# Mixer units that alternate between the two tiles of a pair, y in PSUM, output products ahead of the gate projection

### What is the reference?

```python
h = token_mixer(x)                        # state-space sums over 64 terms, 2048 tokens x 512
proj = h @ W_in.T                         # hidden (4096 wide), gate (4096), B, C, dt
hidden = silu(conv4(proj_hidden))         # causal convolution over 4 tokens
M = (C B^T) * exp(segment sums of A*dt)   # per head, in chunks of 64 tokens
Yd = M @ (hidden * dt)
y = (Yd + state_terms + D * hidden) * silu(gate)
h = layernorm(h + (norm_w * y * rsqrt(mean(y*y) + eps)) @ W_out.T)
h = layernorm(h + (silu(h @ w_gate.T) * (h @ w_up.T)) @ w_down.T)
```

### What was edited?

In the mixer, units now alternate between the two tiles of a pair: unit k is tile k % 2 of the pair and block k % 8 // 2. The output products of a block can so be made in halves of 12, two steps of 12 for each odd unit, three and four steps later, and they stand between the transposes and the gate projection. y is one PSUM bank in place of two SBUF buffers; the gate projection has one bank in place of two; the parts of y lie in a ring of four units (ys). ScalarE's copy of y moves to the end of the step of unit k - 1, VectorE's residue follows its product at once, and the square stays a step later. Three slots hold the split weights, four the parameters. The loop of 8 units is written out in full on every engine. In the last feed-forward steps the statistics, roots and normalizing of the output norm are placed inside the steps, in groups of one block each, and the separate phase is gone. In the token phase the negation of half of x moves from GpSimd to ScalarE.

```diff
+            act.wait_ge(s_inx, 16)
+            nc.scalar.activation(x[64:128], x[64:128], ACT.Copy, scale=-1.0).then_inc(s_negx, 1)
...
-            pool.wait_ge(s_inx, 16)
-            nc.gpsimd.tensor_scalar(x[64:128], x[64:128], -1.0, None, ALU.mult).then_inc(s_negx, 1)
-            pool.wait_ge(s_negx, 1)
...
+            pool.wait_ge(s_negx, 1)
             product(0)
...
+        PAIR = 2 * NT
+        PAIRS = NJ // 2
+        WSLOTS = 3
-        whi = sb("whi", [P, 2, 2 * E], F32R)
-        wlo = sb("wlo", [P, 2, 2 * E], F32R)
-        par = sb("par_j", [P, 2, NPAR])
+        whi = sb("whi", [P, WSLOTS, 2 * E], F32R)
+        wlo = sb("wlo", [P, WSLOTS, 2 * E], F32R)
+        par = sb("par_j", [P, 4, NPAR])
+        two = lambda x: x.rearrange("p (m n) -> p m n", m=2)
+        wohi = [two(g.w2hi[:, 0:2 * E]), sb("wohi1", [P, 2, E], F32R)]
+        wolo = [two(g.w2lo[:, 0:2 * E]), sb("wolo1", [P, 2, E], F32R)]
...
-        y = sb("y", [P, 2, TBW])
-        ye = [sb(f"ye{i}", [P, NT, TBW], F32R) for i in range(2)]
-        yo = [sb(f"yo{i}", [P, 2, TBW], F32R) for i in range(2)]
+        ys = [sb(f"ys{i}", [P, 4, TBW], F32R) for i in range(2)]
         sq = sb("sq", [P, TBW])
         ph = [bank(f"ph{i}") for i in range(2)]
-        pg = [bank(f"pg{i}") for i in range(2)]
+        pg = bank("pg")
         trY = ctx.enter_context(nc.psum_tensor("trY", [P, 2, TBW], F32))
         tr = trY[:, 0, :]
+        y = bank("y")
...
+        half = lambda x, q: x.rearrange("p (c q l) -> p q c l", c=CP, q=2)[:, q]
+
+        def unit(k):
+
+            return k // PAIR * 2 + k % 2, k % PAIR // 2
+
+        def there(k):
+            return 0 <= k < UNITS
+
+        def products(k):
+
+            odd, first = (k - 4, 2) if k % 2 else (k - 3, 0)
+            if not there(odd):
+                return []
+            return [(odd, CP * (odd // 2) + m, CP * unit(odd)[1] + m, m) for m in (first, first + 1)]
+
+        def split_at(k):
+
+            if k % PAIR == 3:
+                return k // PAIR * 2 + 2
+            if k % PAIR == PAIR - 1:
+                return k // PAIR * 2 + 3
...
+            for k in range(UNITS + 2):
+                v, u = k - 1, k - 2
+                if there(k):
+                    j, pair = unit(k)[0], k // PAIR
+                    act.wait_ge(s["Ah"], k + 1)
+                    wait(act, s["conv"], 3 * k)
+                    wait(act, s["hs"], k)
+                    act.wait_ge(s["par"], j + 1)
+                    nc.scalar.activation(flat(cv[:]), ph[k % 2][:], ACT.Identity, bias=par[:, j % 4, 4:5],
+                                         scale=par[:, j % 4, 3:4]).then_inc(s["cv0"], 1)
+                if there(u):
+                    act.wait_ge(s["ylo"], u + 1)
+                    wait(act, s["sqa"], u)
+                    nc.scalar.activation(sq[:], y[:], ACT.Square).then_inc(s["sq"], 1)
+                if there(k):
+                    if k == 0:
+                        split_w(1)
+                    if split_at(k) < NJ:
+                        wait(act, s["Ag"], k)
+                        wait(act, s["y"], 3 * (k - 3))
+                        split_w(split_at(k))
+                    if k % PAIR < 2:
+                        tile = k % PAIR
+                        act.wait_ge(s["wo"], pair * 16 + 16)
+                        wait(act, s["po"], PAIR * 2 * (pair - 1))
+                        act.wait_ge(s["par"], 2 * pair + tile + 1)
+                        nc.scalar.activation(wohi[pair % 2][:, tile], wost[:, tile], ACT.Copy,
+                                             scale=par[:, j % 4, 5:6]).then_inc(s["wohi"], 1)
+                    act.wait_ge(s["conv"], 3 * k + 3)
+                    wait(act, s["tr"], k - 1)
+                    wait(act, s["y"], 3 * k - 3)
+                    nc.scalar.activation(hs[:, k % 2, :], flat(cv[:]), ACT.Silu).then_inc(s["hs"], 1)
+                    act.wait_ge(s["Ag"], k + 1)
+                    nc.scalar.activation(sg[:, k % 2, :], pg[:], ACT.Silu).then_inc(s["sg"], 1)
+                if there(v):
+                    act.wait_ge(s["y"], 3 * v + 3)
+                    wait(act, s["po"], CP * ((v - 4) // 2 + 1))
+                    nc.scalar.activation(ys[0][:, v % 4], y[:], ACT.Copy).then_inc(s["yhi"], 1)
...
+            def accumulate(odd, at, n, m):
+                dve.wait_ge(s["po"], at + 1)
+                wait(dve, s["acc"], at - 15)
+                tt(g.acc[:, n, :], g.acc[:, n, :], po[m % 2][:], ALU.add).then_inc(s["acc"], 1)
+
+            for k in range(UNITS + 4):
                 v = k - 1
+                sums = products(k)
+                if there(v):
+                    j, tb = unit(v)
+                    scales = dtz[:, j // 2 % 2, j % 2, :, tb, :]
+                    dve.wait_ge(s["dtz"], 32 * (j // 2) + 32)
+                    wait(dve, s["Z"], v)
+                    nc.vector.tensor_copy(one[:, :, 0], scales[:, 1]).then_inc(s["one"], 1)
+                    dve.wait_ge(s[f"dec{v % 2}"], 32 * (v // 2) + 32)
+                    wait(dve, s["M"], v)
+                    dve.wait_ge(s["one"], v + 1)
                     nc.vector.tensor_tensor_scan(Z[:].rearrange("p h c l -> p (h c l)"), dec[:, v % 2, :],
                                                  one[:].rearrange("p n l -> p (n l)"), 0.0, ALU.mult, ALU.add).then_inc(s["Z"], 1)
+                    dve.wait_ge(s["tr"], v + 1)
+                    wait(dve, s["Y"], v - 1)
                     tt(Hdt[:, v % 2], tr.rearrange("p (c h d) -> p c h d", c=CP, h=2),
+                       scales[:, 0].rearrange("p (h c) -> p c h", h=2).unsqueeze(3).to_broadcast([P, CP, 2, HD]),
                        ALU.mult).then_inc(s["Hdt"], 1)
+                if there(k):
+                    j = unit(k)[0]
+                    dve.wait_ge(s["cv0"], k + 1)
                     projected = ph[k % 2][:].rearrange("p (c h) -> p c h", c=2)
                     for tap in range(3):
                         late = 3 - tap
                         if tap:
+                            dve.wait_ge(s["conv"], 3 * k + tap)
+                        stt(cv[:, :, late:], projected[:, :, 0:H - late], par[:, j % 4, tap:tap + 1], cv[:, :, late:],
                             ALU.mult, ALU.add).then_inc(s["conv"], 1)
+                    if k % PAIR < 2:
+                        pair, tile = k // PAIR, k % PAIR
+                        dve.wait_ge(s["wohi"], 2 * pair + tile + 1)
+                        stt(wolo[pair % 2][:, tile], wost[:, tile], par[:, j % 4, 5:6], wohi[pair % 2][:, tile].bitcast(F32),
+                            ALU.mult, ALU.subtract).then_inc(s["wolo"], 1)
+                for one_sum in sums:
+                    accumulate(*one_sum)
+                if there(v):
+                    j = unit(v)[0]
+                    dve.wait_ge(s["Y"], v + 1)
+                    wait(dve, s["yhi"], v)
+                    wait(dve, s["sq"], v)
+                    wait(dve, s["ylo"], v)
                     for q in range(2):
+                        stt(half(y[:], q), half(hs[:, v % 2, :], q), par[:, j % 4, 6:7],
                             trY[:, q, 0:CP * CHUNK].rearrange("p (c l) -> p c l", c=CP), ALU.mult, ALU.add).then_inc(s["y"], 1)
+                    dve.wait_ge(s["sg"], v + 1)
+                    dve.wait_ge(s["y"], 3 * v + 2)
+                    tt(y[:], y[:], sg[:, v % 2, :], ALU.mult).then_inc(s["y"], 1)
+                if there(v):
+                    dve.wait_ge(s["yhi"], v + 1)
+                    wait(dve, s["po"], CP * ((v - 4) // 2 + 1))
+                    tt(ys[1][:, v % 4], y[:], ys[0][:, v % 4].bitcast(F32), ALU.subtract).then_inc(s["ylo"], 1)
...
+            for k in range(UNITS + 4):
                 v = k - 1
+                if there(k):
+                    if k % PAIR < 2:
+                        pe.wait_ge(s["whi"], unit(k)[0] + 1)
+                        pe.wait_ge(s["wlo"], unit(k)[0] + 1)
+                    wait(pe, s["conv"], 3 * k - 3)
+                    project(k, 0, ph[k % 2][:]).then_inc(s["Ah"], 1)
+                if there(v):
+                    pe.wait_ge(s["hs"], v + 1)
+                    wait(pe, s["Hdt"], v)
+                    wait(pe, s["y"], 3 * v - 1)
                     for c in range(CP):
                         mm = nc.tensor.transpose(tr[:, P * c:P * c + P], hs[:, v % 2, P * c:P * c + P], g.ident[:])
                     mm.then_inc(s["tr"], 1)
+                for odd, at, n, m in products(k):
+                    pair = odd // PAIR
+                    pe.wait_ge(s["yhi"], odd + 1)
+                    pe.wait_ge(s["ylo"], odd + 1)
+                    pe.wait_ge(s["wohi"], pair * 2 + 2)
+                    pe.wait_ge(s["wolo"], pair * 2 + 2)
+                    wait(pe, s["acc"], at - 1)
+                    cols = slice(P * m, P * m + P)
+                    for tile in range(2):
+                        for a, b in ((0, wohi), (1, wohi), (0, wolo)):
```

(194 more changed lines are left out.)

139 lines of the change are left out of this document (12 added, 127 removed).

### What did one profiled run look like?

One profiled execution on the slowest core, in us unless ns is written; L12 is line 12 of the kernel. 1 busy time (PEld: TensorE's weight loads), 2 busy tenths in 40 slices (PEclk: granted clock), 3 DMA queues, 4 the chain that ended last, 5 costly groups with the idle time before them and its releaser, 6 DMA issues. The chain is left out here.

```text
span 2108.9 us, 36569 instructions
## 1 busy us (share of the span) xinstructions
PE 1902.3 (90%) x12980; PEld 1505.6 (71%) x12980; DVE 1469.0 (70%) x2185; ACT 668.8 (32%) x1114; POOL 604.7 (29%) x395
## 2 busy tenths in 40 slices
PE   0687999999999999999999999999779999999995
PEld 0456777777777777777777777777568888888884
DVE  8867887887888888878878878878643333333335
ACT  1755332332333333323323323323241122112222
POOL 6841332332333323333423323333420000000000
PEclk9999999999999999999999999999779999999998
DMA  1512111111111111111101111110010011000002
GB/s 40 136 39 72 61 48 36 45 61 31 50 51 40 50 31 55 51 36 55 51 31 53 53 33 48 57 35 26 11 36 25 21 30 30 20 20 20 30 1 80
DMA packets 51891, 89.59 MB, mean 42 GB/s; under 512 B 15744, under 2 KB 16640, under 8 KB 51712
## 3 DMA queue, kind: packets, MB, share of 16 engines
q1 hardware_dynamic: 51840, 88.90, 13.6%
HBM read 74.72 MB, written 5.77 MB: 38 GB/s over the span
## 5 line engine op out<-in xcount | busy, mean ns | idle before, releaser
L896 POOL TENSOR_TENSOR M<-Z,G 128x512 f32<-128x512 f32 x128 | 164.5, 1285 | 865.3 <-DVE Z L831 865.3
L850 DVE SCALAR_TENSOR_TENSOR cv<-ph,par_j,cv 128x506 f32<-128x506 f32 (+2 forms) x384 | 285.2, 743 | 14.2 <-ACT cv L791 5.1
L875 DVE TENSOR_TENSOR acc<-acc,po 128x512 f32<-128x512 f32 x256 | 171.7, 686 | 121.8 <-PE po L959 121.8
L804 ACT ACTIVATE hs<-cv 128x512 f32<-128x512 f32 x128 | 81.0, 633 | 441.8 <-DVE cv L850 441.8
L420 PE MATMUL pg<-hhi,whi 128*128 128x512 f32 x512 | 211.7, 413 | 0.0
L420 PE MATMUL ph<-hhi,whi 128*128 128x512 f32 x512 | 207.6, 406 | 3.7 <-DVE wlo L815 3.7
L1245 DVE TENSOR_TENSOR f_y<-f_sg,f_pu 128x512 f32<-128x512 f32 x64 | 44.0, 688 | 234.8 <-PE f_pu L420 234.8
L791 ACT ACTIVATE cv<-ph,par_j 128x512 f32<-128x512 f32 x128 | 98.5, 770 | 328.7 <-PE ph L420 328.7
L959 PE MATMUL po<-w2hi,ye 128*128 128x512 f32 x512 | 174.6, 422 | 30.7 <-DVE acc L875 29.3
L420 PE MATMUL ph<-hhi,wlo 128*128 128x512 f32 x512 | 201.1, 393 | 0.0
L420 PE MATMUL ph<-hlo,whi 128*128 128x512 f32 x512 | 200.8, 392 | 0.0
(11 more groups left out here) (220 smaller groups left out, 4104.1 us busy)
## 6 DMA issues: line engine op xcount, KB each, us to landing
dec<-decay SPq DMA_DIRECT2D x256, 128.0 KB, 2.8
stage<-in_w_mix SPq DMA_DIRECT2D x32, 516.0 KB, 4.1
Vs<-V SPq DMA_DIRECT2D x64, 128.0 KB, 2.3
wost<-in_w_out SPq DMA_DIRECT2D x16, 512.0 KB, 4.8
stage<-in_w_ffn SPq DMA_DIRECT2D x16, 512.0 KB, 3.5
f_wost<-in_w_down SPq DMA_DIRECT2D x8, 512.0 KB, 3.5
out<-acc SPq DMA_DIRECT2D x4, 1024.0 KB, 4.2
x<-in_x SPq DMA_DIRECT2D x1, 1024.0 KB, 5.3
```

The lines of the kernel that those rows point to most:

```text
L804: nc.scalar.activation(hs[:, k % 2, :], flat(cv[:]), ACT.Silu).then_inc(s["hs"], 1)
L850: stt(cv[:, :, late:], projected[:, :, 0:H - late], par[:, k // NT, tap:tap + 1], cv[:, :, late:], ALU.mult, ALU.add).then_inc(s["conv"], 1)
L875: tt(g.acc[:, n, :], g.acc[:, n, :], po[n % 2][:], ALU.add).then_inc(s["acc"], 1)
L896: tt(M[:], Z[:], g.G[:, CP * (v % NT):CP * (v % NT) + CP, :].unsqueeze(1).to_broadcast([P, 2, CP, CHUNK]), ALU.mult).then_inc(s["M"], 1)
```

### How long did it take before?

| | us |
|---|---|
| median of 3 runs | 2111.09 (2110.36 to 2113.32) |
| profiled execution | 2111.01, span 2108.9 |
| PE busy | 1902.3 (90%) |
| DVE busy | 1469.0 (70%) |
| ACT busy, POOL busy | 668.8, 604.7 |
| waits of PE, 300 to 1490 us: for DVE acc, for POOL M, for DVE y | 27.4, 19.4, 6.8 |
| DVE acc (x256), one | 0.686 |
| DVE y minus yhi, mean of one (300 to 1490 us) | 1.445 to 1.477 |
| ACT copy of y (yhi), one | 0.63 |
| DVE start to start of two groups of statistics at the end | 4.4 (2085.05 to 2089.45) |

### What did the forecast say?

The prediction took TensorE to bound the mixer. From 2,111 us it took off 65 in the mixer, 15 at the end and 1 for the negation, giving 2,030 us; predicted 2,031 us, range 2,014 to 2,060.

### What happened to the run time?

The edit saved 4.6% of the run time.

The kernel takes 2014.28 us (median of 4, 2012.66 to 2015.24) against 2110.73 us before on the same chip: a ratio of 0.954, 95% interval 0.952 to 0.956, 96 us less. The forecast was 2,031 us, 80 us less.

The account below looks back on a forecast made before the run.

Parts of the forecast that it names:

- TensorE bounds the mixer, 12.85 and 6.63 us a unit: Mixer: TensorE sets the pace, 12.85 us for a unit with all 24 output products, 6.63 us for one without.
- Some 89 us are waits; as fill, drain and small waits stay, I expect 65 back: Mixer: of its 1,309 us, some 89 are waits, restarts and loop ends beyond 1,220 us of TensorE work; 65 return.
- The loop ends: Mixer loop: its ends were counted with waits and restarts in the some 89 us lost, without a size of their own.
- VectorE needs 8.5 us, with a slack of about 1 us: Mixer, each even unit after the change: VectorE needs 8.5 us against TensorE's 9.5, so TensorE stays the limit.
- Y in PSUM should save 0.8 us on the residue: Mixer, VectorE: y minus yhi takes 1.52 us, products on SBUF and PSUM 0.69, so y in PSUM saves 0.8.
- The change puts the products where VectorE has time to drain both banks: Mixer: 24 products spread over two units, placed so VectorE can empty both po banks; 9.5 us of TensorE every unit.
- The end gives 15 us: After the last sum: three of four 4.4 us statistics groups move under feed-forward matmuls, last store shorter; 15 us less.
- Moving the negation brings 0 to 2 us: Token stage: moving the negation saves 0 to 2 us, entered in the sum as 1 us.
- The adverse case: Mixer: VectorE waits for copy, square, residue in turn, PSUM writes cost more; 10.5 us a unit, kernel 2,130; slower: 0.04.

### Why the prediction had the direction right and the size of the mixer wrong

The forecast was 2,031 us, 80 us less; measured are 2014.28 us, 96 us less, which is the lower end of its range (2,014 to 2,060). Between the two profiled spans lie 98.0 us: 2.3 ahead of the mixer (forecast 0 to 2), 83.7 in it (forecast 65) and 12.0 behind it (forecast 15).

**Main cause of the gain.** In the mixer TensorE waited for VectorE. TensorE's own work is 76.2 us for eight units; before they took 81.64 us, and after they take 76.27. VectorE was late in the units without products, where it ran without a recorded wait and needed 7.16 to 7.82 us and TensorE needs 6.7. What made it late is its residue y minus yhi (the low part of y, which the output products read): with two operands in SBUF it took 1.42 to 1.52 us in place of 0.69, because it started while a GpSimd instruction ran and ended 0.55 us after that one. With y in PSUM and the old order kept, the residue took 0.68 us, eight units 76.6 us, and the kernel 2031.94 us, 79 us less. That run also has one bank for the gate projection and a later square, which were not tried alone; but with y left in SBUF and the residue merely moved away from GpSimd's M, the units without products fell to the same 6.76 us. The even order is the other cure: with it kept and the residue held up to 1.07 us, the kernel took 2015.96 us, and eight units 76.27 us. Whether it is enough at the full 1.42 us wasn't run. The two gains overlap almost wholly and can't be added.

**"TensorE bounds the mixer, 12.85 and 6.63 us a unit."** Half right: it holds for the floor and not for the kernel before, and the reading was a poor sample. The floor taken from it, 64 units of 6.63 us and 64 of 12.43, which is 1,220 us, is right within 1% (1,229 measured). But 6.63 us was the one unit without products that TensorE paced. The next three took 6.91, 7.82 and 7.16 us, and the first one with products 14.55 us, and VectorE has no recorded wait between 1021.4 and 1056.6 us. Eight consecutive units would have shown that.

**"Some 89 us are waits; as fill, drain and small waits stay, I expect 65 back."** This is the term that failed: the share of the waits that comes back. The mixer took 1,312.8 us before, 93 above the floor, and 1,229.0 after, 9 above it, so 84 us came back. The discount of 24 us for fill, drain and small waits was not read from any row. The first and the last pass, fill and drain, became 8.5 us shorter themselves; in an order where VectorE has 1.11 us to spare in every unit no small wait was left, and TensorE idles 6 us in 1,229. The loop ends named among the losses cost nothing: with the loop written out and no other change the kernel took 2110.39 us against 2110.87.

**"VectorE needs 8.5 us, with a slack of about 1 us."** Right: VectorE is busy 7.7 us a unit and waits 0.67 us for ScalarE's copy, a wait that the forecast put at 0.9, 8.35 us together; 1.11 us of idle time is left. But the same average, 8.4 us before, hid that VectorE set the pace in the units without products.

**"Y in PSUM should save 0.8 us on the residue."** The size is right (1.52 to 0.69 us), the reason incomplete. It is not PSUM as such: with y back in SBUF in the new order the residue took 0.693 us and the kernel 2014.28 us, since it runs when GpSimd rests. And with y in PSUM a residue wholly inside a GpSimd instruction took 0.68 us. In these runs it was slow only with the two together, both operands in SBUF and GpSimd running. With y in SBUF and the residue merely moved behind the convolution, it took 0.68 us with GpSimd at rest and 2.83 us behind a GpSimd instruction of 2.39 us, and ended 0.56 us after it. The Trainium skill states this rule ("SBUF — State Buffer", section "Who interferes with whom"): a VectorE instruction with two inputs in SBUF contends with a GpSimd instruction that reads SBUF. It calls the port pair that the two share an exclusive lock, and says that the order of issue decides which of them is blocked. The traces agree: each time the residue started second, and ended 0.55 us after GpSimd's instruction.

That last move alone brought nothing in time (2110.00 us): the units without products fell to 6.76 us, but the products of a step wait for the residue itself, and the units with them rose to between 12.8 and 15.4 us. A freed VectorE pays only if what TensorE waits for doesn't come later by it.

**"The change puts the products where VectorE has time to drain both banks."** The drain works, but the place is not what pays. With the twelve products back at the end of the step the pace was 76.21 us for eight units and the kernel took 2017.98 us, 4 us more, from fill and drain. In the new place the even halves are needed, though: with 24 products in every second step there, TensorE waited 166 us for banks, its granted clock fell to half after the longer gaps so that the same matmuls were busy 98 us more, and the kernel took 2278.90 us.

**"The end gives 15 us."** The term is right, its sum not: from the last sum's end to the span's end it was 24.1 us and is 8.9 us, 15.3 less (2084.73 to 2108.9, and 2002.05 to 2010.9). But between the end of the mixer and the last sum it takes 3.3 us more (589.2 us for 585.9). Just ahead of the last products VectorE is busy without a pause (4.26 of 4.3 us), and its residue comes only behind sums and statistics, at 1993.25 us, so the products start later. TensorE of the kernel after, and its windows:

```profile
1994.04 1.09 PE L1391 MATMUL f_po<-w2hi,f_ye 128*128 128x512 f32 x2 [4.36 <-issue]
```

```profile
1989.70:1994.00 4.30, 0.00 (x0) 0.00 (x0) 4.26 (x13) 0.63 (x2) 0.00 (x0) 1.00 0.00 0
1994.10:1997.40 3.30, 3.30 (x8) 2.62 (x9) 1.32 (x6) 3.30 (x6) 0.00 (x0) 0.51 0.01 4
```

They wait 4.36 us where it was 1.43, and after this rest they run at a granted clock of 0.51 for 3.3 us, the 1.2 GHz level, where after 1.43 us of rest it had stayed at 1.00. Their first pairs take 1.05 to 1.09 us and not 0.61. By these rows the longer rest costs 2.9 us and the clock some 1.7 (an estimate), so 1.3 us came back elsewhere between the mixer and the last sum, which was not followed up. Net, the part behind the mixer gave 12.0 us.

**"Moving the negation brings 0 to 2 us."** The mixer starts 2.3 us sooner. In the profiles it starts at 186.1 to 187.4 us with the token phase of before and at 182.9 to 184.4 us with that of after, so the gain lies ahead of the mixer's steps; that it is the negation was not tried by itself.

**The adverse case**, that one y bank chains copy, square and residue, did not come: ScalarE makes the square of a unit from 1009.30 to 1009.89 us, and VectorE comes to write y again at 1015.29.

Left open: how much the even order brings when the residue costs the full 1.42 us, and what the rings, the slots and the negation bring by themselves.

### What carries over to other kernels?

Where two engines share a loop of uneven steps, read the period of every step in one full pass before naming the bound: the engine that sets the pace can change from step to step, and one sampled step hides it. When an instruction takes twice what its size asks, lay the other engines' timeline beside it before shortening anything; moving it in time or moving one operand to another memory may both free it. Two cures of the same wait don't add up, so price the change by the floor they share, here TensorE's own work, and take something off for fill and drain only where rows show it.

### What did the runs show of the hardware that was not expected?

- A VectorE tensor_tensor with both inputs in SBUF that starts while a GpSimd tensor_tensor runs ends 0.55 us after it, whatever is left of that one: 1.42 us behind M (1.29 us), 2.83 us behind wlo (2.39 us), 1.07 us when it started 0.78 us into M. Alone it takes 0.68, and with one input in PSUM it took 0.68 inside M too. GpSimd's next instruction, which starts while the held residue still runs, takes 1.75 us in place of 1.30.
- TensorE's granted clock fell to half after rests of 2.97 and 4.36 us: in the first case from 1018.1 us on, 1.5 us behind the restart, in the second 0.1 us behind it. In the run with 24 products in every second step it fell after all 30 rests of about 3.0 us and after 20 of the 32 rests of 2.3 to 2.4 us. After the rest of 1.43 us in the kernel before it did not fall; with the residue behind the convolution it fell after one of 16 rests of about 1.4 us (at 727.8 us), and that unit took 16.7 us in place of 15.2. So the length of a rest alone doesn't tell.
